# Two-layer network: VectorE's statistics, moments, inverse and normalisations of the next chunk in five pieces along the tiles

**Profile.** One profiled execution on the slowest core, in us unless ns is written; L12 is line 12 of the kernel. 1 busy time (PEld: TensorE's weight loads), 2 busy tenths in 40 slices (PEclk: granted clock), 3 DMA queues, 4 the chain that ended last, 5 costly groups with the idle time before them and its releaser, 6 DMA issues.

```text
span 2955.1 us, 40978 instructions
## 1 busy us (share of the span) xinstructions
PE 2852.5 (97%) x14818; PEld 1916.9 (65%) x14818; DVE 1988.9 (67%) x3534; ACT 1525.2 (52%) x2788; POOL 1814.4 (61%) x840
## 2 busy tenths in 40 slices
PE   4899999999999999999999999999999999999997
PEld 2787788888888887755555555555555555555456
DVE  7873332322323555768888888888888888888539
ACT  3552232332333321246676667666666667666744
POOL 2676310111100333238999899999899999999854
PEclk8899999999999999999999999999999999999999
DMA  6443100000001567486779887788877789777868
GB/s 217 164 147 123 58 15 15 29 29 29 29 0 62 184 214 220 173 201 137 165 155 192 189 183 158 163 177 192 190 154 165 168 194 190 170 150 163 188 194 300
DMA packets 158650, 431.84 MB, mean 146 GB/s; under 512 B 12501, under 2 KB 30905, under 8 KB 134742
## 3 DMA queue, kind: packets, MB, share of 16 engines
q0 software_dynamic: 26208, 190.85, 32.8%
q1 hardware_dynamic: 132248, 238.41, 25.2%
HBM read 144.51 MB, written 92.31 MB: 80 GB/s over the span
## 4 chain that ended last, share of the span: by engine, by line
DMA 22%; POOL 16%; PE 11%; issue 6%; DVE 1%; ACT 0%; POOLq 0%; DVEq 0%; SPq 0%; ACTq 0%
DMA pair<-pair 13%; POOL pair L2007 9%; DMA pair<-raw_weight 5%; DMA raw_weight<-pair 4%; PE psum L1759 3%; PE psum L1771 3%; PE psum L1744 2%; POOL raw_weight L2007 2%; POOL pair L2002 2%; POOL pair L1984 1%; POOL v_out L1970 1%; PE psum L37 1%; PE psum L39 1%; PE psum L38 1%; PE psum L1799 1%
## 5 line engine op out<-in xcount | busy, mean ns | idle before, releaser
L1890 DVE TENSOR_REDUCE part_max<-psum 128x1 f32<-128x512 f32 x1984 | 1211.7, 679 | 165.5 <-PE psum L1744 160.0
L1856 ACT ACTIVATE probs<-psum 128x512 f32<-128x512 f32 x2048 | 1042.3, 614 | 448.0 <-PE psum L1759 446.2
L1759 PE MATMUL psum<-queries,keys 128*128 128x512 f32 x2048 | 838.6, 412 | 7.8 <-PEq L2403 3.1
L2007 POOL TENSOR_TENSOR pair<-probs 128x2048 f32<-128x2048 f32 x163 | 767.8, 4717 | 85.4 <-ACT probs L1856 83.3
L1744 PE MATMUL psum<-keys,queries 128*128 128x512 f32 x1984 | 788.3, 398 | 0.5
L1759 PEld LDWEIGHTS psum<-queries,keys 128*128 128x128 f32 x2048 | 383.7, 188 | 342.7 <-issue 214.5
L1771 PE MATMUL psum<-probs,values 128*32 128x512 f32 x4096 | 507.0, 600 | 0.0
L1081 DVE TENSOR_TENSOR h_lo<-w_stage,h_hi 128x512 fp32r<-128x512 f32 x128 | 101.0, 790 | 484.3 <-ACT h_hi L989 484.2
L1744 PEld LDWEIGHTS psum<-keys,queries 128*128 128x128 f32 x1984 | 373.6, 188 | 76.2 <-DVE part_max L1890 23.8
L982 ACT ACTIVATE w_stage<-psum,b_col 128x512 f32<-128x512 f32 x128 | 88.3, 690 | 481.7 <-PE psum L39 480.9
L1771 PEld LDWEIGHTS psum<-probs,values 128*32 128x32 f32 x4096 | 107.1, 109 | 241.7 <-ACT probs L1856 125.7
(11 more groups left out here) (346 smaller groups left out, 4075.1 us busy)
## 6 DMA issues: line engine op xcount, KB each, us to landing
pair<-pair POOLq DMA_DIRECT2D x113, 1024.0 KB, 8.1
pair<-raw_weight POOLq DMA_DIRECT2D x35, 1024.0 KB, 8.1
raw_weight<-pair POOLq DMA_DIRECT2D x34, 1024.0 KB, 7.9
queries<-q_parts SPq DMA_DIRECT2D x96, 256.0 KB, 4.0
keys<-k_parts SPq DMA_DIRECT2D x42, 512.0 KB, 7.9
s_x<-in_x_dram SPq DMA_DIRECT2D x8, 1024.0 KB, 8.1
s_y<-in_x_dram SPq DMA_DIRECT2D x8, 1024.0 KB, 5.4
y_rows<-s_y SPq DMA_DIRECT2D x8, 1024.0 KB, 4.7
```

Source lines behind the costliest of these rows:

```text
L1759: nc.tensor.matmul(psum[:, SC + unit % 3, :], keys[place(count)[0]][:, h, kt * P:(kt + 1) * P], queries[count % NQ][:, h, :], start=True, ...
L1856: act.activation(probs[tile % NPROB][:, h, :], psum[:, SC + unit % 3, :], ACT.Exp).then_inc(exp_ready, 1)
L1890: dve.tensor_reduce(part_max[:, h * TT + qt, kc:kc + 1], max_slot(), AX.X, ALU.max).then_inc(max_read, 1)
L2007: pool.tensor_tensor(target[:, :, :], even[:, :, :], odd[:, :, :], ALU.add).then_inc(pair_ready, 1)
```

**Timings so far.**

| | before |
|---|---|
| time, median of 3 runs | 2956.81 us (2954.97 to 2958.14) |
| profiled execution: its time, its span | 2956.91 us, 2955.1 us |
| mean granted TensorE clock | 0.985 |
| TensorE busy, whole span | 2852.5 us (97%) |
| VectorE busy, whole span | 1988.9 us (67%) |
| ScalarE busy, whole span | 1525.2 us (52%) |
| GpSimd busy, whole span | 1814.4 us (61%) |

**Reference program.**

```python
y_norm = _ln(y) * (1 + scale_c[:, None]) + shift_c[:, None]
y_mod = y_norm * (1 + scale_ff[:, None]) + shift_ff[:, None]
h = jax.nn.gelu(y_mod @ W1 + b1)          # 512 -> 2048
ff_y = h @ W2 + b2                        # 2048 -> 512
return y + gate_ff[:, None] * ff_y
# _ln(x) = (x - mean) * rsqrt(var + 1e-05), over the 512 features
```

**Modification.** VectorE's block of work for the next chunk is cut into five pieces, each ahead of one tile's subtraction: the statistics at tile 8 (`LN_TILE`), the moments at 9, the inverse at 11, two normalisations at 12 and two at 13. Each normalisation now signals by itself, so the semaphore counts four per chunk instead of one, and its readers wait for four times the count. The square root stays at tile 10 of ScalarE.

```diff
         def front(i, b, ks=range(KT)):
             c = 2 * i + b
-            pe.wait_ge(norm_ready, c + 1)
+            pe.wait_ge(norm_ready, TT * (c + 1))
...
+        def tile_statistics(i, b):
+            dve.wait_ge(y_ld[b], 16 * (i + 1))
+            ln_tiles(dve, y[b], stats, stat)
+
         def moments(i, b):
             c = 2 * i + b
-            dve.wait_ge(y_ld[b], 16 * (i + 1))
-            ln_tiles(dve, y[b], stats, stat)
             ln_moments(dve, stats, mean2, var, diff, stat, MOMENT_STEPS * c)
 
-        def normalise(i, b):
+        def invert(i, b):
 
             c = 2 * i + b
             dve.wait_ge(root_ready, c + 1)
             ln_inverse(dve, root, mean2, var, inv, off, ln_chain, INVERSE_STEPS * c)
+
+        def normalise(i, b, ts):
+
+            c = 2 * i + b
             dve.wait_ge(ln_chain, INVERSE_STEPS * (c + 1))
             dve.wait_ge(tr_ready, KT * c)
-            for t in range(TT):
-                nrm = dve.tensor_scalar(norm[:, t, :], y[b][:, t, :], inv[:, t:t + 1], off[:, t:t + 1], ALU.mult, ALU.add)
-            nrm.then_inc(norm_ready, 1)
+            for t in ts:
+                dve.tensor_scalar(norm[:, t, :], y[b][:, t, :], inv[:, t:t + 1], off[:, t:t + 1], ALU.mult, ALU.add).then_inc(norm_ready, 1)
...
                 if j == LN_TILE and nxt:
+                    tile_statistics(*nxt)
+                if j == LN_TILE + 1 and nxt:
                     moments(*nxt)
-                if j == LN_TILE + 2 and nxt:
-                    normalise(*nxt)
+                if j == LN_TILE + 3 and nxt:
+                    invert(*nxt)
+                if j == LN_TILE + 4 and nxt:
+                    normalise(*nxt, range(0, TT // 2))
+                if j == LN_TILE + 5 and nxt:
+                    normalise(*nxt, range(TT // 2, TT))
                 dve.wait_ge(ghi_ready, FT * c + j + 1)
```

More of the change, by code:

```diff
@@ L1017, in vector @@
         state_space["finished"](dve)
-        dve.sem_inc(norm_ready, 1)
+        dve.sem_inc(norm_ready, TT)
         dve.sem_inc(stat, MOMENT_STEPS)
@@ L1115, in back @@
             c = 2 * i + b
-            pool.wait_ge(norm_ready, c + 1)
+            pool.wait_ge(norm_ready, TT * (c + 1))
             for t in range(TT):
@@ L1159, in rows_read @@
         engine.wait_ge(tr_ready, KT * (B * NCH + 1))
-        engine.wait_ge(norm_ready, B * NCH + 1)
+        engine.wait_ge(norm_ready, TT * (B * NCH + 1))
         stored(engine)
```

**Predicted.** The prediction took TensorE to bound the kernel in the two-layer network. Removing a 5.2 us stall in the first chunk and allowing 0.7 us for a new one gave 2956.8 - 5.2 + 0.7 = 2952.3 us, range 2949 to 2957.

**Effect.** The kernel needs nearly the same time, 0.27% less.

The changed kernel took 2947.62 us (median of 9 runs, 2945.88 to 2951.57), the kernel before 2956.88 us (9 runs, 2952.54 to 2958.41). The ratio is 0.9973, 95% interval 0.9964 to 0.9982: 9.3 us faster by the medians, 5.3 to 10.6 us by the interval. The forecast was 2952.3 us.

A forecast was written before the change was run, and what follows sets the result against it.

The forecast's parts named there:

- What bounds it: Two-layer network from 346 us on: TensorE busy 90.99 of 91.00 us, so spreading VectorE's block gives nothing back there.
- Where the gain lies, and that the wait goes: First chunk, tile 10: its subtraction, freed from inverse and normalisations, can start near 304.3; TensorE's 5.2 us stall goes.
- The sum: Whole kernel: 2956.8 us less the 5.2 us stall plus 0.7 us for a new one gives 2952.3 us.
- the wait alone: First chunk: TensorE's 5.2 us stall for one subtraction was the only saving counted.
- a new stall at tile 11: First chunk: the next subtraction, behind a 5.6 us inverse, ends near 313.5 instead of 313.2; 0.7 us allowed.
- The way to a loss: First chunk: inverse slowed by GpSimd's lift holds tile 11's subtraction, later passes pay a little: 2958 us; over 0.2% slower: 0.05.

**Why the prediction was wrong: the half clock behind the wait was left out.**

**The main cause.** In the first chunk of the network TensorE idled 5.38 us for one subtraction of VectorE, and the granted clock then stood at 0.50 for its next matmuls, which cost another 2.04 us. The subtraction was late because the inverse and the four normalisations for the next chunk, slowed by GpSimd beside them, stood ahead of it. The change removes both losses: the distance from the subtraction of tile 9 to that of tile 13 fell from 29.22 to 21.76 us, by 7.46 us. With the five pieces in four chunks, the first among them, the kernel took 2949.9 us against 2957.1 for the kernel before (2.4 to 7.7 us faster). With the pieces in the other four alone it took 2958.8 us and gained nothing.

**What bounds it: right.** The prediction said that TensorE is full in the later chunks, so that spreading VectorE's block gains nothing there. TensorE was busy 90.99 of 91.00 us in such a stretch before and after, and the run with the pieces in four later chunks alone was no faster.

**Where the gain lies, and that the wait goes: right.** It named the subtraction of tile 10, held by inverse and normalisations that are slow beside GpSimd, and put its new start near 304.3; it was 304.57. TensorE's wait for it, 5.2 us, is gone. That GpSimd was the reason was read from two durations and is now shown, though for other work than the prediction named first. It named the splitting of weights, which in the kernel before ended at 307.1 us; the normalisations ran from 306.0 to 311.7, mostly beside GpSimd's lift (the bias rows times the gate, and the additions behind them). With the lift alone moved behind the normalisations, these took 2.75 us in place of 5.73 and the kernel 2953.5 us against 2957.1 (1.2 to 6.5 us faster).

**The sum: wrong.** It was 2956.8 - 5.2 + 0.7 = 2952.3 us, a gain of 4.5 us; measured were 9.3 us (5.3 to 10.6), and 2947.6 us lies under the range of 2949 to 2957. Two terms fail.

- The gain was taken as the wait alone. This wait had a second price, the clock that was granted behind it, and the prediction put that at nothing without a reason. The rows for it were in the trace of the kernel before: a granted clock of 0.73 from 308 to 314 us, 0.50 from 314 to 316 and 0.60 from 316 to 318. The prediction looked at the clock of the later chunks only, where it is 1.00. The missing term is 2.0 us. With 22 spare matmuls put into the gap of the kernel before, so that TensorE waited 0.5 us there and no longer, the clock stayed at 1.00 and the twelve matmuls behind it took 2.86 us instead of 4.76.
- For a new stall at tile 11 it charged 0.7 us; there was none. It took TensorE to want that subtraction 14.35 us behind the start of that of tile 9; the accumulation that uses it started 14.66 us behind, at 313.79. The inverse did run beside GpSimd again (5.2 us), but its last operation took 0.16 us in place of 1.21 and the subtraction 0.69, which ended at 311.6 and not near 313.5.

With both mended the sum is 2956.8 - 5.2 - 2.0 = 2949.6 us. That is inside the interval of the gain, if 2.0 us above the median. The network does not keep all of it either: in the two profiled executions the lead of 7.2 us at the end of the first chunk is 5.8 us at the end of the network (the next paragraph has 0.9 of these 1.4 us), 7.2 us at the start of the attention and 5.3 us at the end of the span. So the trace of the network explains 5.8 us of the 9.3, which lies in the interval of 5.3 to 10.6. The rest is open. A single execution gains and loses over a microsecond outside the network, and nothing in later chunks was shown to gain.

**The way to a loss: did not come.** The prediction's strongest way to a loss was that the inverse would hold the subtraction of tile 11 as long as that of tile 10 had been held, and that later loop passes would pay a little. The inverse did hold it, but within its slack. A little did come back on a later loop pass, in the third chunk: TensorE waits 0.7 us for the subtraction of tile 0, and its matmuls stand 1.11 us apart there in place of 0.23. These are that subtraction and GpSimd's addition of the lift beside it, first before, then after:

```profile
438.68 0.83 DVE L1081 TENSOR_TENSOR h_lo<-w_stage,h_hi 128x512 fp32r<-128x512 f32 x1 [1.42 <-ACT h_hi L989]
438.92 5.95 POOL L1118 TENSOR_TENSOR y_first<-y_first,aux 128x512 f32<-128x512 f32 x4
```

```profile
431.78 1.80 DVE L1092 TENSOR_TENSOR h_lo<-w_stage,h_hi 128x512 fp32r<-128x512 f32 x1 [1.70 <-ACT h_hi L989]
431.74 5.93 POOL L1129 TENSOR_TENSOR y_first<-y_first,aux 128x512 f32<-128x512 f32 x4
```

Before, the subtraction started 0.24 us ahead of GpSimd's addition and took 0.83 us; after, it started 0.04 us behind it and took 1.80. All seven traces fall into these two kinds. In the kernel before, with the pieces in the other four chunks alone and with GpSimd's lift moved it started 0.04 to 0.30 us ahead and took 0.69 to 0.91 us. After the change, with the pieces in the first chunk and three others alone, with a single cut and with the spare matmuls it started 0.04 to 0.14 us behind and took 1.70 to 1.80 us, with a wait of TensorE of 0.6 to 0.7 us. The run with the spare matmuls leaves VectorE's order as it was, so this loss needs no cut of the block. What shifts the start by these tenths of a microsecond was not tried.

**How many cuts it needs.** With one cut, the four normalisations moved from ahead of tile 10 to ahead of tile 11 and everything else left, the kernel took 2950.8 us against 2957.1 (4.1 to 9.5 us faster), and the first chunk gave 6.41 of the 7.46 us. Most of the gain is in not having inverse and normalisations ahead of the same subtraction.

**The port and the clock.** The Trainium skill, page "SBUF — State Buffer", section "SBUF: two separate sides", states that VectorE and GpSimd share a pair of ports as an exclusive lock, held for a whole instruction; an operation of VectorE takes it when it runs in a mode that uses both ports or, against an operation of GpSimd that reads SBUF, when it has two inputs there. This case's traces agree: in the first chunk, before and after, operations of the inverse on 128x4 took 1.0 to 1.4 us beside GpSimd's operations of some 1.3 us, and 0.16 us when they fell between two of them. The Trainium skill, page "TensorE: Matmul & The Clock Gate", section "Wait — 56ns, not 53.3ns?", states for matmuls of 512 columns a distance from start to start of 426.7 ns at 1.2 GHz and 215.7 ns at 2.4 GHz. The trace has 0.43 us behind the wait, as stated, and 0.227 us at full clock, a little more.

**What to carry to other kernels.**

Work that an engine does on the side costs nothing until it holds one hand-over longer than the slack of that hand-over; look for the chunk in which it is longer than in the others, here the first, and cut it only as far as the slack needs. When a change removes a wait of TensorE, read the granted clock behind that wait as well, and add what the matmuls there lose. When VectorE is slow beside GpSimd, moving GpSimd's work is a second remedy: one wait of GpSimd's for the second chunk's normalisation gave 5.6 us of the first chunk in its profile, and 3.6 us of the time (1.2 to 6.5).

**What was not expected of the hardware.**

- Waits of TensorE of 0.7 and 1.5 us for this subtraction left the granted clock at 1.00; those of 5.2 and 5.3 us were followed by matmuls at 0.50.
- A start of VectorE's subtraction 0.04 us ahead of GpSimd's addition or 0.04 us behind it made the difference between 0.69 and 1.80 us (the third chunk, with the pieces in four later chunks alone and after the change).
- Not every operation of VectorE is slowed beside GpSimd. In the first chunk four statistics of 128x512 took 2.46 us beside GpSimd's subtractions and 2.47 us in a later chunk, and the reciprocal took 0.17 to 0.18 us. The operations on 128x4 behind it took up to 1.42 us, and four normalisations 5.73 us instead of 1.92. These are the kernel before's timeline rows of a later and of the first chunk:

```profile
385.33 2.47 DVE L55 BATCH_NORM_STATS2 ffn_stats<-y_first 128x6 f32<-128x512 f32 x4
398.41 1.92 DVE L1039 TENSOR_SCALAR norm<-y_first,ffn_ln_inv,ffn_ln_off 128x512 f32<-128x512 f32 x4
```

```profile
289.87 2.46 DVE L55 BATCH_NORM_STATS2 ffn_stats<-w_stage 128x6 f32<-128x512 f32 x4
```
